# Second-weight loads, row loads and two products put in another order in an attention and feed-forward kernel

### Which function is being tuned?

```python
# x: (8, 4096, 1024)
encR = x @ R
A = softmax(encR @ x.T + causal_mask)          # per sequence
x = layernorm(x + A @ x)
# bitlinear: ternary weights (per-tensor mean-abs scale), int8 rows (per-row absmax)
h = gelu(bitlinear(x, W1, b1))                 # 1024 -> 4096
x = layernorm(x + bitlinear(h, W2, b2))        # 4096 -> 1024
```

### Which lines change?

GpSimd's eight loads of the second weight are issued behind the first two row adds and a wait for tile 1's transpose (`s_xt` at 32). SyncE issues tile `a`'s two transposes of hidden rows ahead of the two row loads of the step. In the last step with new tiles, TensorE does the second half of `mm1(b)` ahead of P5 and P7, and VectorE quantizes tile b ahead of `c22_first`; in the step after it VectorE does `c21_first` and `c11` ahead of `final`.

```diff
@@ sync_prog
                     out_store(a - 3)
+                if s < NP:
+                    h_turn(a, 0)
+                    h_turn(a, 1)
+                if s >= 2:
                     for k in (a + 4, a + 5):
                         if k < NT:
                             y1_load(k)
                 if s < NP:
-                    h_turn(a, 0)
-                    h_turn(a, 1)
                     if a + 2 < NT:
                         x_turn(a + 2)
@@ gpsimd_prog
             b2_add(0)
-            q.wait_ge(s_exp, n_exp)
-            for n in range(6, 14):
-                w2_load(q, n)
...
                 if s == 0:
+                    q.wait_ge(s_exp, n_exp)
                     enc_add(4)
                     enc_add(5)
+                    q.wait_ge(s_xt, 32)
+                    for n in range(6, 14):
+                        w2_load(q, n)
@@ vector_prog
                 if s == NP:
                     fsums(p)
+                    c21_first(p)
+                    c11(p)
...
-                if 1 <= s <= NP:
+                if 1 <= s < NP:
                     c21_first(p)
...
-                if 1 <= s <= NP:
+                if 1 <= s < NP:
                     c11(p)
...
+                if s == NP - 1:
+                    red(b, 1)
+                    red(b, 2)
+                    quant_h(b)
                 if 1 <= s <= NP:
                     c22_first(p)
...
-                if s < NP:
+                if s < NP - 1:
                     red(b, 1)
                     red(b, 2)
                     quant_h(b)
@@ tensor_prog
                     mm1(b, 0)
+                if s == NP - 1:
+                    mm1(b, 1)
                 if s:
                     product(p, "P5")
                     product(p, "P7")
-                if s < NP:
+                if s < NP - 1:
                     mm1(b, 1)
```

### What does the profiler show before the change?

The page is one execution under the profiler, slowest core; times in us unless marked ns, Lnnn a source line. Parts: engine busy times, 40 slices in busy tenths (PEclk is TensorE's granted clock), DMA queues, the critical chain, the costliest instruction groups (busy, mean ns, idle before and its releaser), DMA issues.

```text
span 1537.6 us, 23927 instructions; the slowest of 8 cores (1524.3 to 1537.6 us)
## 1 busy us (share of the span) xinstructions
PE 1481.7 (96%) x7636; PEld 688.8 (45%) x7636; DVE 926.9 (60%) x1786; ACT 661.0 (43%) x1046; POOL 222.9 (14%) x276
## 2 busy tenths in 40 slices
PE   6899999999999999969979999999999999999996
PEld 3445545545544544424434444444444444444442
DVE  2433355554553554357756877777787787778754
ACT  4456644535323423434434443543445354444432
POOL 1100001112343441210101101101110110110000
PEclk9999999999999999989989999999999999999999
DMA  8997568863344339964567445636643563463211
GB/s 238 219 252 222 176 197 244 245 195 103 129 129 159 107 103 281 264 109 81 93 68 128 109 69 119 130 79 98 133 113 61 119 141 92 76 130 74 52 47 62
DMA packets 145067, 209.25 MB, mean 136 GB/s; under 512 B 95792, under 2 KB 98864, under 8 KB 144944
## 3 DMA queue, kind: packets, MB, share of 16 engines
q1 hardware_dynamic: 115008, 106.52, 28.0%
q0 software_dynamic: 17408, 55.58, 19.5%
q10 hardware_dynamic: 12528, 45.62, 9.2%
HBM read 146.87 MB, written 45.09 MB: 125 GB/s over the span
## 4 chain that ended last, share of the span: by engine, by line
PE 89%; DMA 4%; DVE 2%; issue 2%; ACT 1%; SPq 0%; DVEq 0%; POOLq 0%; ACTq 0%
PE bank L1426 27%; PE pav L1466 22%; PE pav L1386 15%; PE bank L1360 14%; PE bank L1344 6%; DMA med<-med 3%; PE bank L1322 2%; PE bank L1418 1%; DMA y1pre_h<-med 1%; PE bank L1332 1%; PE bank L1310 1%; DMA big<-enc 1%; DVE stats L1107 1%; DVE med L1140 0%; ACT big L855 0%
## 5 line engine op out<-in xcount | busy, mean ns | idle before, releaser
L1360 PE MATMUL bank<-big,med 128*128 128x512 bf16 (+3 forms) x1152 | 249.4, 361 | 1.4 <-DVE med L994 1.4
L1386 PE MATMUL pav<-big,med 128*128 128x512 bf16 x1056 | 233.1, 379 | 3.0 <-ACT med L795 3.0
L1466 PE MATMUL pav<-big,med 128*128 128x512 fp8e4 x1024 | 228.8, 379 | 3.1 <-DVE med L1140 2.0
L1426 PE MATMUL bank<-big 128*128 128x512 fp8e4 x1024 | 230.0, 383 | 0.0
L1426 PE MATMUL bank<-big,med 128*128 128x512 fp8e4 x1024 | 228.3, 381 | 0.0
L855 ACT ACTIVATE big<-bank,stats 128x512 f32<-128x512 f32 x128 | 88.0, 687 | 253.2 <-PE bank L1426 250.1
L1466 PE MATMUL pav<-big 128*128 128x512 fp8e4 x768 | 173.6, 379 | 1.3 <-ACT med L937 1.3
L1386 PEld LDWEIGHTS pav<-big,med 128*128 128x128 bf16 x1056 | 102.7, 98 | 123.6 <-issue 3.6
L1014 DVE TENSOR_SCALAR_CACHE_REDUCE med<-bank 128x512 f32<-128x512 f32 x84 | 57.7, 691 | 163.6 <-PE bank L1360 159.8
L1466 PEld LDWEIGHTS pav<-big,med 128*128 128x128 f16 x1024 | 100.0, 98 | 124.4 <-issue 4.0
L1426 PEld LDWEIGHTS bank<-big 128*128 128x128 bf16 x1024 | 98.4, 99 | 123.5 <-issue 12.3
(11 more groups left out here) (111 smaller groups left out, 1503.7 us busy)
## 6 DMA issues: line engine op xcount, KB each, us to landing
med<-w1t SPq DMA_DIRECT2D x33, 512.0 KB, 7.6
y1pre_h<-med ACTq DMA_DIRECT2D x32, 512.0 KB, 5.0
med<-w2t SPq DMA_DIRECT2D x31, 512.0 KB, 4.2
med<-y1pre_h SPq DMA_DIRECT2D x24, 512.0 KB, 4.2
med<-enc POOLq DMA_DIRECT2D x24, 512.0 KB, 8.6
med<-b2r_i POOLq DMA_DIRECT2D x24, 512.0 KB, 5.6
out<-med SPq DMA_DIRECT2D x24, 512.0 KB, 3.1
med<-w1t ACTq DMA_DIRECT2D x18, 512.0 KB, 6.9
```

Source lines behind the costliest of these rows:

```text
L1360: mm = t.matmul(b[:, 0:w], encR(e)[:, 128 * (qi % 4):128 * (qi % 4 + 1)], efm(e, 512 * s, 512 * s + w), start=(e == 0), stop=(e == 7))
L1386: mm = t.matmul(pav[:, 512 * hf:512 * (hf + 1)], AT_sb(p)[:, 128 * n:128 * (n + 1)], etm(bb)[:, 512 * hf:512 * (hf + 1)], start=(last == 1 ...
L1426: mm = t.matmul(bank[pf.slot[i, sup]][:, :], xf[:, 128 * d:128 * (d + 1)], w1tb(d)[:, 512 * sup:512 * (sup + 1)], start=False, stop=(d == 7))
L1466: mm = t.matmul(pav[:, 512 * half:512 * (half + 1)], fm(a)[:, 128 * c:128 * (c + 1)], w2b(b, c), start=(first and c == 0), stop=(c == 15), ...
```

### What were the times without the change?

| what | before |
| --- | --- |
| time, median of 3 runs | 1535.22 us (1531.04 to 1536.76) |
| profiled execution: time, span of the slowest core | 1540.11 us, 1537.6 us |
| spans of the eight cores | 1524.3 to 1537.6 us |
| TensorE busy | 1481.7 us (96%) |
| VectorE, ScalarE, GpSimd busy | 926.9, 661.0, 222.9 us |
| granted TensorE clock, mean of each core | 0.990 to 0.994 |
| row load (`med<-y1pre_h`, 512 KB), issue to landing, median | 4.2 us |
| TensorE's waits before P2, P6, P5 of the last pair | 1.34, 1.99, 1.11 us |

### What happened to the run time?

The edit cost 2.3% of the run time.

The changed kernel took 1572.96 us (median of 4 runs, 1566.28 to 1685.24) against 1535.99 us (1531.04 to 1537.22): 2.3% slower, ratio 1.0232 with a 95% interval of 1.0189 to 1.0276. The profiled execution took 1566.28 us; its slowest core, core 3, spans 1564.5 us, and the mean of the eight spans rose from 1529.9 to 1555.4 us.

What follows compares the result with a forecast made beforehand. The prediction took the kernel as bound by TensorE, busy 96% of the span, so that only waits leaving it idle cost time. Its sum was 1535 - 5 - 6 + 21 = 1545 us, range 1519 to 1565.

Steps and rivals of the forecast that it cites:

- The price of the row loads: Steps 2 to 13: row loads issued behind both transposes delay GpSimd's second row add, rstd and P7; 21 us lost.
- The 1.75 us lost in each step: Before P7: loads queued behind two transposes take 1.5 to 2 us more, beyond the 3.0 us slack; TensorE loses it.
- The hold of the second weight's eight loads: Start of feed-forward part: holding them until tile 1's transpose lands removes most of TensorE's 10.41 us gap; 5 us gained.
- I give half back and count 5 us gained: At the start: the held 4 MB fall on tile 0's hidden transposes, some 10 us earlier too, so 5 us remain gained.
- The late transpose at step 2: TensorE's 7.74 us wait behind a late transpose of hidden rows; issued ahead of the row loads it lands in time: 6 us gained.
- The last pair but one: Its reordering moves work the end doesn't wait for: saves P5's 1.11 us wait, adds about 1 us before last gelu inputs; zero.

### Why was the prediction right in its direction and too small?

The main cause, as runs show it: SyncE now issues the two row loads of a step behind tile a's two transposes of hidden rows. This makes GpSimd's row adds late, and with them the rstd, a reciprocal root that GpSimd computes after them. VectorE waits for that rstd ahead of the drain that frees the half of the accumulator for the product P7. TensorE then waits before P7 in each of the twelve steps 2 to 13, 17.2 to 20.6 us in sum on each core. With that order alone the kernel took 1558.82 us against 1532.55; with everything but that order 1538.85 us; and with the late loads kept but the rstd moved ahead of the row adds 1539.35 us.

The prediction was 1545 us with an upper end of 1565; the kernel took 1572.96. It got the direction from this one cost. Two gains that it set against the cost did not come, and the cost itself was put too low.

- **The price of the row loads: right in its chain, too low in its size.** The prediction put it at 12 x 1.75 = 21 us, through this chain, and the twelve waits measure 19.1 us in the mean of the cores. But the kernel with this order alone rose by 26 us, and the changed kernel became faster by about 31 us when the loads were put back. Two things were not in the sum. After some of the waits TensorE went on at half its clock for a while: on the slowest core of the kernel with this order alone four of the twelve P7 took 1.6 to 1.7 us longer, 6.6 us together, on top of 21.6 us of waits. And the sum was for one core, while the time is that of the slowest: with this order alone the mean of the eight spans rose by 21.6 us, but the slowest core stood 9 to 12 us above that mean, where it had stood 3 to 6 us above it before. Why the cores lose so unevenly stays open.
- **The 1.75 us lost in each step: about right, by luck in part.** The prediction took 1.5 to 2 us more for loads queued behind transposes; no measurement stood behind that figure. The loads took 4.9 us from issue to landing in the median, against 4.2 us before, so only 0.7 us of it is there. In the step that the prediction worked from, the rest is the second row add, which starts 1.2 us after the first because GpSimd issues one after the other. The step came 4.4 us late against a slack of 3.0 us, and TensorE waited 1.38 us.
- **The hold of the second weight's eight loads: wrong, and of the wrong sign.** The step that failed is "I give half back and count 5 us gained". The wait at tile 1 was 10.4 us on the slowest core and did go. But the transposes that now met the loads are tile 0's two hidden ones and, behind them in SyncE's order, tile 2's; TensorE waited 14.6 us at tile 2. With the hold alone the kernel was 0.35% slower (ratio 1.0035, interval 1.0023 to 1.0047), some 5 us lost in place of 5 us gained. Wherever the 4 MB were put in this stretch, they met transposes: held longer still, they moved the gap to P2 of the first pair (10.6 us), and the kernel was 0.32% slower. The Trainium skill says in "DMA: Bandwidth & Descriptors", section "Queues, rings and completion order", that each DMA engine goes round the queues that have work for it, a packet at a time. The traces agree in that a transpose that meets the loads comes late: with the longer hold tile 1's transpose was used 4.6 us after its issue (658.80 to 663.41), with the loads under way it took 13.7 us before the change.
- **The late transpose at step 2: the wait went, the gain of 6 us did not come.** The prediction read a 7.74 us wait on the core that it looked at and counted 6 us. Of the eight cores of that trace only that one had the wait. None of the changed kernel has it, but neither has any core of the kernel with the row loads put back, nor of the kernel with the hold alone, which keep the old order and are no faster than before. So it was an event of one core in one execution, and the step that failed is to count it as a cost of every execution.
- **The last pair but one: right, as far as the runs can tell.** It was counted as zero. The kernel with hold and last pair changed stands at a ratio of 1.0031, with the hold alone at 1.0035. On the slowest core of the changed kernel the waits of 1.34 us before P2 and 1.99 us before P6 of the last pair are what they were, and the 1.11 us before P5 was bought with 0.93 us before the last gelu inputs.

The sum was -5 - 6 + 21 = +10 us. The changed kernel came out 2.3% slower, about 36 us. Measured by parts it is about +5 us for the hold, about 0 for step 2 and the end, and +26 us for the row loads alone, or +31 us by putting them back; 31 to 36 us together, within the interval of the ratio (29 to 42 us). So of the missing 26 us the hold accounts for some 10, step 2 for 6, and the row loads for 5 to 10. In the profiled executions the mean of the eight spans rose by 25.5 us: 21.8 us of that are waits of TensorE, 3.6 us busy time of TensorE (1479.5 to 1483.1 us). That is less than 36 us at least in part because the profiled execution of the changed kernel, at 1566.28 us, was its fastest and that of the kernel before, at 1540.11 us, slower than all its timed runs.

### What carries over to other kernels?

An order that is moved on one engine's queue delays every order that waits for it on other queues and whatever stands behind those: follow the move through each in-order queue, and look above all for small computations queued behind a wait for a transfer. Here a 0.9 us computation on GpSimd, moved ahead of two waiting orders, gave back as much as putting the loads of twelve steps back in their place (1.0044 and 1.0031 of the time before, against 1.0232). A gap that comes from a burst of loads meeting short transfers moves with the burst: before holding the burst back, look at what it meets at its new place. A gap seen on one core of one execution is worth counting only if other cores or executions have it too. And a cost worked out for one core is too low for the slowest of eight when the cores lose unevenly.

### What did the runs show of the hardware?

A short wait of TensorE can cost more than itself. The twelve waits before P7 are followed by P7 at its usual speed or at a lower one; three of them on core 3 of the changed kernel, by its timeline:

```profile
956.73 3.61 PE L1475 MATMUL pav<-big 128*128 128x512 fp8e4 x16 [2.89 <-DVE med L1161]
...
1122.55 5.30 PE L1475 MATMUL pav<-big 128*128 128x512 fp8e4 x16 [2.06 <-DVE med L1161]
...
1178.84 3.61 PE L1475 MATMUL pav<-big 128*128 128x512 fp8e4 x16 [0.91 <-DVE med L1161]
```

After a wait of 2.06 us P7 took 5.30 us, 1.7 us more than usual, while after one of 2.89 us it ran at its usual 3.61 us. The granted clock shows it: 0.83 over the 10 us from 1120, where it is 1.00 in the stretches without such a wait. That is part of P7 at the lower of the two levels, 1.2 GHz, and the rest at 2.4 GHz. The length of the wait alone did not decide it here. On the eight cores of this trace and of that with the row loads alone moved, 20 of the 192 P7 behind such a wait were slowed.

A DMA transpose of 128 x 2048 int8 values within the core's memory usually lands in a few microseconds: the 83 transposes between 690 and 1450 us on the slowest core of the changed kernel, these and the smaller ones of 128 x 1280, have a median of 3.2 us. Beside 4 MB of loads it took over 20 us: in the kernel with nothing changed but the hold of the eight loads, one issued at 665.92 was used at 688.40.
